# First graph's scores as banded fp32 products, adjacency on VectorE, second graph stacked in six loads

**Profiler page.** One profiled execution on the slowest core, in us unless ns is written; L12 is line 12 of the kernel. 1 busy time (PEld: TensorE's weight loads), 2 busy tenths in 40 slices (PEclk: granted clock), 3 DMA queues, 4 the chain that ended last, 5 costly groups with the idle time before them and its releaser, 6 DMA issues.

```text
span 206.1 us, 5317 instructions; the slowest of 8 cores (203.8 to 206.1 us)
## 1 busy us (share of the span) xinstructions
PE 181.5 (88%) x1785; PEld 134.7 (65%) x1805; DVE 174.9 (85%) x528; ACT 163.9 (80%) x341; POOL 49.6 (24%) x81
## 2 busy tenths in 40 slices
PE   6899969999999999999999899999998988555970
PEld 2447647777778878764797788545876767434750
DVE  7458969899999899988565899999899888899694
ACT  4768969999989997984626794189999989999940
POOL 8126000992112033112011424420020152002022
PEclk9999999999999999999999999999999999999698
DMA  5949999588956000000000000000000000000011
GB/s 122 187 138 128 126 206 262 107 127 102 142 171 101 0 5 5 0 5 0 0 3 0 0 3 2 0 0 5 0 3 2 0 3 13 13 2 5 0 28 51
DMA packets 8458, 10.64 MB, mean 52 GB/s; under 512 B 1296, under 2 KB 7184, under 8 KB 8432
## 3 DMA queue, kind: packets, MB, share of 16 engines
q1 hardware_dynamic: 5712, 7.02, 15.9%
q0 software_dynamic: 2432, 2.89, 10.8%
q10 hardware_dynamic: 288, 0.39, 0.6%
HBM read 10.30 MB, written 2.10 MB: 60 GB/s over the span
## 4 chain that ended last, share of the span: by engine, by line
PE 41%; DVE 27%; issue 11%; ACT 9%; DMA 8%; SPq 2%; DVEq 0%; POOL 0%; ACTq 0%
PE tr_ps L846 13%; DVE masked L1318 8%; PE acc_ps L859 6%; PE work_ps L973 5%; DMA stack<-parts_d 5%; PE work_ps L953 5%; ACT masked L1180 3%; DVE probsT L1324 3%; ACT probs L1123 3%; DMA xT_s<-xT_in 2%; PE scores_ps L890 2%; SPq L607 2%; PE work_ps L942 2%; DVE stats L1358 2%; DVE stats L1349 1%
## 5 line engine op out<-in xcount | busy, mean ns | idle before, releaser
L846 PE MATMUL tr_ps<-ident,probs 128*128 128x128 f32 x416 | 63.5, 279 | 10.1 <-ACT probs L1123 4.9
L846 PEld LDWEIGHTS tr_ps<-ident,probs 128*128 128x128 f32 x416 | 48.0, 142 | 23.3 <-ACT probs L1123 11.6
L1128 ACT ACTIVATE probsT<-tr_ps 128x512 f32<-128x512 f32 x68 | 39.5, 594 | 12.5 <-PE tr_ps L846 12.3
L1118 ACT ACTIVATE probs<-masked,negmax 128x512 f32<-128x512 f32 x64 | 43.7, 723 | 0.1
L1318 DVE CUSTOM_DVE_ANT_0 masked<-scores_ps,bias 128x512 f32<-128x512 f32 x51 | 34.5, 685 | 4.4 <-PE scores_ps L890 3.3
L1324 DVE COPY probsT<-tr_ps 128x512 f32<-128x512 f32 x36 | 24.5, 687 | 6.8 <-PE tr_ps L846 6.6
L1123 ACT ACTIVATE probs<-masked 128x512 f32<-128x512 f32 x40 | 28.6, 716 | 0.9
L730 POOL TENSOR_TENSOR rstd<-mv,half_neg 128x2 f32<-128x2 f32 x16 | 11.2, 701 | 74.3 <-DVE mv L1352 74.3
L973 PE MATMUL work_ps<-stack,y_parts 128*128 128x512 bf16 x91 | 22.8, 379 | 0.5 <-ACT y_parts L1167 0.3
L1180 ACT ACTIVATE masked<-masked,st 128x513 f32<-128x513 f32 x32 | 21.9, 715 | 0.2 <-DVE masked L1318 0.2
L737 POOL TENSOR_TENSOR rstd<-mv,half_neg 128x1 f32<-128x1 f32 x16 | 10.3, 650 | 47.0 <-DVE mv L1360 47.0
(11 more groups left out here) (207 smaller groups left out, 323.5 us busy)
## 6 DMA issues: line engine op xcount, KB each, us to landing
stack<-parts_d SPq DMA_DIRECT2D x42, 64.0 KB, 3.6
parts_d<-scratch SPq DMA_DIRECT2D x12, 128.0 KB, 4.0
adj_s<-adj_in POOLq DMA_DIRECT2D x2, 512.0 KB, 11.0
adjT_s<-adjT_in POOLq DMA_DIRECT2D x2, 512.0 KB, 12.6
rest_s<-rest_w_in SPq DMA_DIRECT2D x1, 901.0 KB, 6.1
more_s<-more_w_in SPq DMA_DIRECT2D x1, 578.0 KB, 12.2
x_s<-x_in SPq DMA_DIRECT2D x2, 256.0 KB, 15.2
out<-x_s SPq DMA_DIRECT2D x8, 64.0 KB, 1.6
```

The costliest lines, as they stand in the source:

```text
L846: ins = nc.tensor.transpose(tr[t % 2][:, c * P:(c + 1) * P], probs[:, t % DEEP, c * P:(c + 1) * P], ident[:])
L1118: nc.scalar.activation(probs[:, t % DEEP, :], masked[:, t % DEEP, 0:N], ACT.Exp, bias=negmax[:, t:t + 1], scale=-1.0).then_inc(exp_done, 1)
L1128: nc.scalar.activation(probsT[:, t % TURNED_DEEP], chunks(tr[t % 2]), ACT.Copy).then_inc(evac_act, 1)
```

**Old kernel.**

| what | before |
|---|---|
| median of 3 runs | 209.88 us (208.39 to 210.03) |
| profiled execution: its time / its span | 208.25 / 206.1 us |
| busy: PE, DVE, ACT | 181.5, 174.9, 163.9 us (88%, 85%, 80%) |
| same, 30 to 60 us | 29.48, 27.87, 28.27 of 30 us |
| first mask on VectorE starts | 13.96 us |
| one symmetric sum (L807 to L810) starts / the next work starts | 14.70 / 15.41 us |
| four copies of the sums to the bias (L1270), 10 to 90 us | 2.7 us |
| granted TensorE clock, 0 to 160 us | 1.00 |

**Reference program.**

```python
allowed = (adj > 0) | (jnp.swapaxes(adj, 1, 2) > 0) | eye
qkv = x @ Wqkv.T + bqkv
q, k, v = jnp.split(qkv, 3, axis=-1)   # then 8 heads of 16
scores = jnp.einsum('bhqd,bhkd->bhqk', q * scale, k)
scores = jnp.where(allowed[:, None], scores, -jnp.inf)
attn = jax.nn.softmax(scores, axis=-1)
ctx = jnp.einsum('bhqk,bhkd->bhqd', attn, v)
...
x = _layernorm(x + ff, ln2_g, ln2_b)
```

**Patch.** The first graph's q and k are projected with weights that put each head's 16 rows at the start of a band of 32 (zeros behind); two groups of four heads, so four fp32 projections. For one block of 128 queries the scores of four heads are four fp32 products, each over one band of 32 rows, into four banks; the fourth is one of the two work banks. The symmetric adjacency is summed on VectorE from the adjacency and its transpose, of which the first 128 rows are loaded first and the other 384 rows behind them. The tile order is the same for both graphs. The second graph's stack is read from DRAM in six loads a group of four heads, instead of sixteen, with repeated rows. The list of planned starts is new; so are some places of buffers.

```diff
-OPENING = [(2 * k + h, c) for k in range(G0 // 2) for c in range(2) for h in range(2)] + [(h, BLOCKS) for h in range(G0)]
-TILE_ORDER = [OPENING + [tile for tile in HALF_MAJOR if tile not in OPENING], HALF_MAJOR]
+TILE_ORDER = [HALF_MAJOR] * BATCH
...
-STACK_HEADS = [[slice(G0, H0)], [slice(0, G0), slice(G0, H0)]]
-SHARED = 10
+SPARE = {NUMBER[0, 0, G0 * g + G0 - 1, c]: spare((0, 0, G0 * g, c)) for g in range(GROUPS) for c in range(C)}
...
-FIRST = [("wq", P), ("wk", P), ("bq", 1), ("bk", 1)]
+FIRST = [(f"w{side}0", P) for side in "qk"] + [(f"b{side}0", 1) for side in "qk"]
+SECOND = [(f"w{side}1", P) for side in "qk"] + [(f"b{side}1", 1) for side in "qk"]
 VALUE = [("wv", P), ("bv", P)]
-PREP = [("w3", P), ("w2gT", P), ("a2", 2), ("a3", 2 * H3), ("b3c", 1)]
+STACK_LOADS = 2 * len(set(Q_PARTS))
+PREP = [("wq", P), ("wk", P), ("bq", 1), ("bk", 1), ("w3", P), ("w2gT", P), ("a2", 2), ("a3", 2 * H3), ("b3c", 1)]
...
-        def load_stack(engine, b, heads, products, loaded):
-
-            for n in products:
-                side, k = divmod(n, PRODUCTS)
-                part = (Q_PARTS, K_PARTS)[side][k]
-                engine.dma_start(stack[b][k * DH:(k + 1) * DH, side, heads], parts_d[b, side, part, :, heads])\
+        def load_stack(engine, heads, loaded):
+
+            row = 0
+            for part in sorted(set(Q_PARTS)):
+                n = Q_PARTS.count(part)
+                rows = slice(row * DH, (row + n) * DH)
+                engine.dma_start(stack[rows, 0, heads],
+                                 parts_d[0, part, :, heads].unsqueeze(1).broadcast_to([DH, n, G0, N])).then_inc(loaded, 16)
+                engine.dma_start(stack[rows, 1, heads], parts_d[1, 0:n, :, heads].rearrange("k d h i -> d k h i"))\
                     .then_inc(loaded, 16)
-
-        def stack_ready(b, group):
-
-            return stack_loaded[b][group], 16 * (2 * PRODUCTS if b else SHARED)
+                row += n
+
+        def score_bank(t):
+
+            if t >= T0:
+                return scores0[(t - T0) % SCORE_BANKS]
+            if t % G0 < SCORE_BANKS:
+                return scores0[t % G0]
+            return work[WORK.index((0, SPARE[t])) % 2]
...
-            for b in range(BATCH):
-                for side in range(2):
-                    for part, ready in enumerate((hi_ready, mid_ready, lo_ready)):
-                        sp.wait_ge(ready[b], side + 1)
-                        sp.dma_start(parts_d[b, side, part].rearrange("d h i -> (d h) i"), parts[:, side, part])\
-                            .then_inc(parts_stored[b], 16)
-                sp.wait_ge(parts_stored[b], 16 * 2 * 3)
-                for heads, loaded in zip(STACK_HEADS[b], stack_loaded[b]):
-                    load_stack(sp, b, heads, range(2 * PRODUCTS if b else SHARED), loaded)
-                if b == 0:
-                    sp.dma_start(more_s[:], more_w).then_inc(more_loaded, 16)
-                    for k in range(BATCH):
-                        sp.dma_start(x_s[k][:], x[k].rearrange("(c p) d -> p c d", p=P)).then_inc(x_loaded[k], 16)
+            sp.wait_ge(adj_first, 16 * 2)
+            sp.dma_start(second_s[:], second_w).then_inc(second_loaded, 16)
+            sp.dma_start(value_s[:], value_w).then_inc(value_loaded, 16)
+            sp.wait_ge(adj_loaded[0], 16)
+            sp.dma_start(more_s[:], more_w).then_inc(more_loaded, 16)
+            for k in range(BATCH):
+                sp.dma_start(x_s[k][:], x[k].rearrange("(c p) d -> p c d", p=P)).then_inc(x_loaded[k], 16)
+            for side in range(2):
+                for part, ready in enumerate((hi_ready, mid_ready, lo_ready)):
+                    sp.wait_ge(ready, side + 1)
+                    sp.dma_start(parts_d[side, part].rearrange("d h i -> (d h) i"), parts[:, side, part]).then_inc(parts_stored, 16)
+            sp.wait_ge(parts_stored, 16 * 2 * 3)
+            for g in range(GROUPS):
+                load_stack(sp, slice(g * G0, (g + 1) * G0), stack_loaded[g])
...
+            load_adj(adj_s[0][:, 0:1], adj[0, 0:P], adj_first)
+            load_adj(adjT_s[0][:, 0:1], adjT[0, 0:P], adj_first)
...
-            load_adj(adj_s[0], adj[0], adj_loaded[0])
+            load_adj(adj_s[0][:, 1:], adj[0, P:], adj_loaded[0])
+            load_adj(adjT_s[0][:, 1:], adjT[0, P:], adjT_loaded[0])
...
-            pool.wait_ge(parts_stored[0], 16 * 2 * 3)
-            load_stack(pool, 0, STACK_HEADS[0][0], range(SHARED, 2 * PRODUCTS), stack_shared)
-            load_adj(adj_s[1], adj[1], adj_loaded[1])
-            load_adj(adjT_s[1], adjT[1], adjT_loaded[1])
+            load_adj(adj_s[1][:], adj[1], adj_loaded[1])
+            load_adj(adjT_s[1][:], adjT[1], adjT_loaded[1])
...
+            def wide_step(b, part):
+
+                g, side = part
+                pe.wait_ge((first_loaded, second_loaded)[g], 16)
+                pe.wait_ge(xT_loaded[b], 16)
+                nc.tensor.matmul(begin(b, f"wide{g}{side}")[:], w[f"w{'qk'[side]}{g}"], xT_s[b][:], start=True, stop=True)\
+                    .then_inc(work_done[b], 1)
+
             def qk_step(b, side):
-                pe.wait_ge(first_loaded, 16)
+                pe.wait_ge(prep_loaded, 16)
                 pe.wait_ge(xT_loaded[b], 16)
                 name = "qk"[side]
                 nc.tensor.matmul(begin(b, name)[:], w["w" + name], xT_s[b][:], start=True, stop=True)\
                     .then_inc(work_done[b], 1)
-
-            def sym_step(b, c):
-
-                pe.wait_ge(adj_loaded[b], 16)
-                pe.wait_ge(ident_h_ready, 1)
-                ps, own = begin(b, f"sym{c}"), slice(c * P, (c + 1) * P)
-                nc.tensor.matmul(ps[:], ident_h[:], adj_s[b][:, c, :], start=True, stop=False)
-                for k in range(C):
-                    nc.tensor.matmul(ps[:, k * P:(k + 1) * P], adj_s[b][:, k, own], ident_h[:], start=False, stop=False)
-                nc.tensor.matmul(ps[:, own], ident_h[:], ident_h[:], start=False, stop=True).then_inc(work_done[b], 1)
-
-            def select_step(b, j):
-
-                h, side = divmod(j, 2)
-                if j == 0:
-                    pe.wait_ge(select_ready, 2 * 3)
-                ps = begin(b, f"select{j}")
-                for part, ready in enumerate((hi_ready, mid_ready, lo_ready)):
-                    pe.wait_ge(ready[b], side + 1)
-                    ins = nc.tensor.matmul(ps[:], select[:, side, part, h].rearrange("p k d -> p (k d)"),
-                                           parts[:, side, part, :], start=(part == 0), stop=(part == 2))
-                ins.then_inc(work_done[b], 1)
...
+            def quad_step(b, t):
+
+                tile = TILES[t]
+                _layer, _b, first, c = tile
+                g = first // G0
+                if c == 0:
+                    for side in range(2):
+                        pe.wait_ge(*taken(b, f"wide{g}{side}"))
+                if t:
+                    pe.wait_ge(masked_done, t - 1)
+                banks = scores0 + [begin(b, spare(tile))]
+                for k in range(G0):
+                    at = 32 * k
+                    nc.tensor.matmul(banks[k][:], wide[at:at + 32, 0, g, c * P:(c + 1) * P], wide[at:at + 32, 1, g, :],
+                                     start=True, stop=True, tile_position=(at, 0)).then_inc(scores_done, 1)
+
             def score_step(b, t):
                 _layer, _b, h, c = TILES[t]
-                starts = [heads.start for heads in STACK_HEADS[b]]
-                if c == 0 and h in starts:
-                    pe.wait_ge(*stack_ready(b, starts.index(h)))
-                    if b == 0:
-                        pe.wait_ge(stack_shared, 16 * (2 * PRODUCTS - SHARED))
-                elif c == 0 and b == 0 and h < G0:
-                    pe.wait_ge(*taken(b, f"select{2 * h}"))
-                    pe.wait_ge(*taken(b, f"select{2 * h + 1}"))
-                if t >= len(scores0):
-                    pe.wait_ge(masked_done, t - len(scores0) + 1)
-                nc.tensor.matmul(scores0[t % len(scores0)][:], stack[b][:, 0, h, c * P:(c + 1) * P], stack[b][:, 1, h, :],
+                if c == 0 and h % G0 == 0:
+                    pe.wait_ge(stack_loaded[h // G0], 16 * STACK_LOADS)
+                pe.wait_ge(masked_done, bank_before(t) + 1)
+                nc.tensor.matmul(scores0[(t - T0) % SCORE_BANKS][:], stack[:, 0, h, c * P:(c + 1) * P], stack[:, 1, h, :],
...
-            for side in range(2):
-                for part in range(3):
-                    n, rows = rows_of(side, part)
-                    nc.scalar.activation(select[:, side, part, :, rows, :],
-                                         ident.rearrange("p (d h) -> p h d", d=DH)[:, 0:G0].unsqueeze(2)
-                                         .broadcast_to([P, G0, n, DH]), ACT.Copy).then_inc(select_ready, 1)
-
...
+            def wide_out_step(b, part):
+                g, side = part
+                ps, read = take(b, f"wide{g}{side}")
```

(173 more changed lines are left out.)

68 lines of the change are left out of this document (27 added, 41 removed), and 111 rows, old and new, of the table STARTS.

**Predicted.** From 30 to 90 us TensorE, VectorE and ScalarE together bound the kernel; the opening pays only as its waits end earlier. 209.9 less 3.5 (1.5 opening, 2 lighter stretch) gives 206.4 us, range 201.5 to 211.

**Effect.** Slower: a run takes 2.3% more time than it did.

The changed kernel takes 214.24 us (median of 4 runs, 213.01 to 214.67), against 209.25 us before (4 runs beside it, 208.39 to 210.03). The ratio is 1.0231, with a 95% interval of 1.0177 to 1.0285: slower by 5.0 us. The forecast was 206.4 us and faster.

What follows compares the result with a forecast made beforehand.

Steps and rivals of the forecast that it cites:

- the head start: Opening: first mask 5 us sooner, mostly turned into a wait for adjacency blocks 1 to 3; 1.5 us credited.
- TensorE is left about 5 us lighter: TensorE: 24 selection products (6.3 us) and four symmetric sums (2.2 us) go; projections and quads add some back.
- ScalarE and VectorE together 4 to 5 us: Copies, splitting and bias steps go, new copies and masks come: 4 to 5 us less together, or 2 us of time.
- the full stretch: 30 to 90 us, TensorE, VectorE and ScalarE all over 90% busy; 2 us credited from lighter work.
- The tail is unchanged: End of the kernel: no gain or loss expected.
- The first mask at about 8.5 us: Opening: projection at 4.9 us, a copy and a quad allow the first mask at about 8.5 us, not 13.96 us.
- A quad: First graph's scores: four banded products in 0.9 to 1.1 us if row bands overlap; eight cost up to 1.6 us more.
- The strongest rival: First graph's scores: row bands don't overlap, adding 22 us less about 7 us saved, about 225 us; slower overall 0.16.
- The milder one: Quads' held banks leave 0.5 us bubbles in eight groups, late adjacency 2 us more: about 212 us; slower overall 0.16.
- Adjacency blocks 1 to 3 at 15 to 17 us: Opening: the first graph's remaining adjacency blocks, with the transpose behind on the same queue, should come at 15 to 17 us.

Runs made afterwards that it cites:

- the early loads: The changed kernel with the second group's weights and the value weights loaded without the wait for the adjacency's first block; 209.33 us, ratio 0.9994 to the kernel before.

**Why the prediction was wrong.**

The forecast was 3.5 us faster; the kernel became 5.0 us slower. The main cause is one new wait ahead of two loads. With the change SyncE asks for the weights of the second group of heads only when the first block of the adjacency is there, at 7.3 us, and they land at 15.5 us on the slowest core. TensorE has its work in a fixed order, the second group's projection stands next, and so it idled for 7.5 us and ran the next 5.9 us nearly all at half clock (granted 0.50). With that wait alone taken out of SyncE's queue the kernel took 209.33 us, 0.9994 of the kernel before (0.9976 to 1.0012), instead of 1.0231. That is 4.9 us of the 8.5 us between the forecast and the result. The rest is that even without the wait the kernel is no faster than before: the head start mostly ran out in the opening, and the end of the kernel, taken as unchanged, became longer.

Point by point:

- *The head start mostly turns into a wait for the adjacency, and value, projection and sum work fills part of it; 1.5 us credited.* This is the step that failed most. A wait was foreseen, but its filling was taken for granted: the projection and the value product needed weights from the same late queue (the value weights were issued at 7.7 us and took 8.8 us). The diff shows the new line, a wait for the adjacency ahead of two loads, and it was read as order and not as a time. The adjacency itself was ready for block 1 at 12.4 us on the slowest core, 3 us before the weights.
- *TensorE is left about 5 us lighter, ScalarE and VectorE together 4 to 5 us, which gives 2 us in the full stretch.* ScalarE and VectorE were 8.1 us less busy together, more than forecast, all of it on ScalarE (means of eight cores: 163.7 to 154.4 us, and 175.0 to 176.3 us). TensorE was only 2.4 us less busy with the early loads (182.3 to 179.8 us), half of the forecast; from 180 us on it was 1.8 us busier than before (15.9 against 14.0 us). And the work went from the wrong place. The view by source line of the kernel before puts all 24 selection products in the opening, which the changed kernel spends waiting:

```profile
L820 PE MATMUL work_ps<-scratch,rel_sums x24: 379/379/390, 9.4 to 18.4; 128*128 128x512 bf16 x24
```

  With the early loads TensorE is 1.9 us behind at 30 us and has 0.6 us less to do after it (155.3 against 155.8 us). So hardly anything of what follows 30 us became lighter. That reading is from the traces; no run moved this work by itself.
- *The tail is unchanged.* This step failed too. The second graph's last block sum in the third layer is the same work in all kernels, so it marks the start of the tail. Lines of it for the kernel before and for the early loads, core 4 of each (the second time is its last start):

```profile
L1029 PE MATMUL scores_ps<-gat_s,probsT x16: 275/275/347, 161.5 to 166.9; 128*128 128x128 f32 x16
```

```profile
L1043 PE MATMUL scores_ps<-gat_s,probsT x16: 275/275/347, 161.3 to 166.6; 128*128 128x128 f32 x16
```

  From there to the end of the core's span it takes 38.1 to 39.2 us on the eight cores before, 40.7 to 41.7 us after the change and 40.7 to 41.5 us with the early loads, 2.5 us more on average. With the early loads the cores are 0.6 us ahead at this point and 1.9 us behind at the end, in the two executions that were profiled; over all runs the mean span is 0.7 us longer (206.4 against 205.7 us) and the slowest core level. So the tail takes back more than had been gained up to it. The new list of planned starts puts ScalarE's steps in another order there: each tile of the fourth layer needs a leaky ReLU (the lines shown) and an exponential behind it. ScalarE's order of time before, then with the early loads, core 4 of each:

```profile
175.85 1.32 ACT L1180 ACTIVATE masked<-masked,st 128x513 f32<-128x513 f32 x2
178.49 1.32 ACT L1180 ACTIVATE masked<-masked,st 128x513 f32<-128x513 f32 x2
```

```profile
175.99 0.71 ACT L1180 ACTIVATE masked<-masked,st 128x513 f32<-128x513 f32 x1
177.52 0.71 ACT L1180 ACTIVATE masked<-masked,st 128x513 f32<-128x513 f32 x1
179.04 0.71 ACT L1180 ACTIVATE masked<-masked,st 128x513 f32<-128x513 f32 x1
```

  Before, ScalarE took two tiles together, a pair in 2.64 us; now it takes one in 1.52 us. TensorE's granted clock from 180 to 188 us is also lower, 0.64 against 0.97 (means of the eight cores). Whether the order, the clock or both make the tail longer stays open, as no run changed either.
- *The first mask at about 8.5 us instead of 13.96 us.* Measured 8.48 us on the slowest core and up to 10.86 us on another. The size was right and it was worth little: with the weights loaded early the thirteenth tile was masked at 26.9 to 28.2 us, where the kernel before had it at 28.4 to 29.7 us, so some 1.5 us of 4 to 5 were left. With VectorE's wait for the other rows gone, or the copy of V put ahead of it, the second quad came 0.65 us sooner on average, and 0.1 to 1.1 us arrived at the end (209.23 and 208.96 us against 209.33 us with the early loads alone; as ratios 0.9940 and 0.9946 on one chip against 0.9994 on another).
- *A quad, four banded score products, takes 0.9 to 1.1 us if the row bands overlap.* They do: 1.07 us. The strongest rival, 225 us for bands that don't overlap, is refuted. The milder one, 212 us from held banks and a late adjacency, came closer in time, for another reason: a held bank did show, with 1.99 us of idle time ahead of the second quad once the loads came early, and the lost wait of 7.5 us was not in it.
- *Adjacency blocks 1 to 3 at 15 to 17 us.* Too late by 1 to 3 us: the mask of block 1 started at 12.4 to 14.3 us on the eight cores.

**What to carry to other kernels.**

Read each new wait in front of a DMA issue as a time: when it ends, what the queues carry then, and who needs the data next in a fixed order. A load of 129 KB cost 2.8 us at 0.7 us and 8.2 us at 7.3 us. Work taken away counts only in the stretch from which it is taken, so place it by its start times before crediting it. Where a change brings a new order of all later steps, no later stage may be taken as unchanged. And where the result is the slowest core's, ask for the latest of the eight, not for the one in the profile.

**What the runs showed of the hardware.**

The same 129 KB on the same queue landed in 2.8 us early and in 6.5 to 8.4 us behind the adjacency loads that GpSimd had issued; holding back the second graph's loads made it 5.4 to 7.4 us. The DMA engines' busy share from 10 to 16 us was full after the change (1.06 to 1.10 on the eight cores). This agrees with the Trainium skill (DMA: Bandwidth & Descriptors, "Issuing engines are not separate DMA queues"), by which transfers run on the same 16 engines and interleave whoever starts them.

After 7.5 us without work TensorE's granted clock was 0.50, its lower level of 1.2 GHz, from 16 to 20 us, though the engine was busy again for all of those 4 us; a projection took 1.87 us instead of 0.86 us. With 34 bf16 products put into the idle time the clock was 1.00 up to 20 us on the core profiled.

Two short steps of VectorE took four to five times as long on core 0 while GpSimd summed the second graph's adjacency (26.43 to 30.98 us). VectorE's and GpSimd's order of time there:

```profile
26.52 1.14 DVE L1275 TENSOR_TENSOR bias<-bias,ident_h 128x128 bf16<-128x128 bf16 x1
27.70 1.15 DVE L1277 TENSOR_SCALAR bias<-bias 128x512 bf16<-128x512 bf16 x1
```

```profile
26.43 4.55 POOL L724 TENSOR_TENSOR bias<-adj_s,adjT_s 128x512 bf16<-128x512 bf16 x4 [16.80 <-DMA adjT_s<-adjT_in]
```

Elsewhere the same two take 0.23 and 0.29 us; here each took as long as one of GpSimd's four sums, 1.14 us. The copies from PSUM and the masks that followed kept their usual 0.68 us. The Trainium skill (GPSIMD Engine Reference, "Specifications") says that the SBUF interface is shared and that the two contend when VectorE runs an instruction in a two-port mode or with two SBUF inputs. The first of the two steps, an add of two SBUF tiles, agrees with it; whether the second, with one input, ran in such a mode no trace shows. On that core the fourth quad came 5.6 us after the third, on each of the seven others 4.2 us, which fits core 0 being the slowest of the eight; no run tested it.
